# Layer 0's feed-forward: VectorE's side jobs and ScalarE's first raw weight pieces placed elsewhere in the loop

## The diff under test

The jobs stay the same, and their places in the instruction streams move. The down weights are scaled batch by batch: the first ahead of the loop, the second in tile 1, chunk 2; the down product waits for the batch it needs. The normalisation of tile 2 goes to tile 0, chunk 0, that of tile 3 to tile 1, chunk 2, and the statistics of tile 3 from tile 0, chunk 3 to tile 1, chunk 0. Layer 1's statistics no longer follow the addition of the down product at once; those of tiles 0 and 1 come at chunk 2 of tiles 2 and 3, and those of tile 2 at chunk 4 of tile 3. Layer 1's first two normalisations come at chunk 2 of tile 3. ScalarE takes raw pieces 0 and 1 behind the silus of chunks 1 and 2, no longer ahead of the first silu.

```diff
--- before.py
+++ after.py
@@ -417,7 +417,7 @@
             for L in range(2):
                 s = S[L]
                 if L:
-                    sp.wait_ge(w_conv, 2)
+                    sp.wait_ge(w_conv, 1 + B)
                     sp.dma_start(rope[:, 0, :], rope_cos).then_inc(rope_in, 16)
                     sp.dma_start(rope[:, 1, :], rope_sin).then_inc(rope_in, 16)
                 def store_parts(n):
@@ -803,9 +803,8 @@
                 s = S[L]
                 if n == 0:
                     pe.wait_ge(s["y_add"], 2 * NTILE)
-                    if L == 0:
-                        pe.wait_ge(w_conv, 2)
-                if L == 0:
+                if L == 0:
+                    pe.wait_ge(w_conv, 2 + n // 2)
                     pe.wait_ge(s["gmul"], gate_use(0, n, C0 - 1) + 1)
                 else:
                     pe.wait_ge(s["g_parts"], C1 * (n + 1))
@@ -1030,6 +1029,8 @@
                                        scale=sgu[:, 0, c:c + 1]).then_inc(s["sil"], 1)
                         if c == TURN_IN_AT + 1 and n + 1 < NTILE:
                             features(L, "f", n + 1, 2)
+                        if n == 0 and c in (TURN_IN_AT + 1, TURN_IN_AT + 2):
+                            ternary_input(c - TURN_IN_AT - 1)
                         if piece_at(n, c) is not None and piece_at(n, c) + 2 < TERN:
                             ternary_input(piece_at(n, c) + 2)
                     else:
@@ -1075,9 +1076,6 @@
                 features(L, "f", 0, 2)
                 if L:
                     hidden_high(0)
-                if L == 0:
-                    ternary_input(0)
-                    ternary_input(1)
                 if L == 0:
                     act.wait_ge(s_in, 32)
                 for n in range(NTILE):
@@ -1348,15 +1346,12 @@
                 if L == 0:
                     dve.wait_ge(s_in, 32)
 
-                    def down_weights():
-
-                        for b in range(B):
-                            own.step(dve.tensor_tensor(gsd[:, b, :], sdb[:, 0, :], gb[:, 0, b, :], ALU.mult))
-                        for b in range(B):
-                            ins = dve.scalar_tensor_tensor(out=wd0[b], in0=draw[:, :, :], scalar=-128.0,
-                                                           in1=gsd[:, b, :].unsqueeze(1).to_broadcast([P, C0, D]),
-                                                           op0=ALU.add, op1=ALU.mult)
-                        ins.then_inc(w_conv, 1)
+                    def down_weights(b):
+
+                        own.step(dve.tensor_tensor(gsd[:, b, :], sdb[:, 0, :], gb[:, 0, b, :], ALU.mult))
+                        dve.scalar_tensor_tensor(out=wd0[b], in0=draw[:, :, :], scalar=-128.0,
+                                                 in1=gsd[:, b, :].unsqueeze(1).to_broadcast([P, C0, D]),
+                                                 op0=ALU.add, op1=ALU.mult).then_inc(w_conv, 1)
 
                     def ternary_scale(i):
 
@@ -1382,10 +1377,18 @@
                             dve.wait_ge(s["d_mm"], 2 * n + j + 1)
                             r = xres[:, KT * n + 2 * j:KT * n + 2 * j + 2, :].rearrange("p t d -> p (t d)")
                             dve.tensor_tensor(r, ps[:, 6 + j, :], r, ALU.add).then_inc(s["d_add"], 1)
+
+                    def next_statistics(n):
+
                         dve.wait_ge(s["d_add"], 2 * (n + 1))
-                        if n < NTILE - 1:
-                            statistics(n)
-
+                        statistics(n)
+
+                    def next_input(n):
+
+                        dve.wait_ge(s["f_tr"], NTILE - 1 + n)
+                        normalise(S[1], "p", n)
+
+                    down_weights(0)
                     for n in range(NTILE):
                         for c in range(C0):
                             m_ = C0 * n + c
@@ -1398,22 +1401,26 @@
                             if piece_at(n, c) is not None:
                                 ternary_scale(piece_at(n, c))
                                 ternary_limits(piece_at(n, c))
-                            if m_ == 2:
-                                down_weights()
-                            if m_ == 3:
+                            if n == 0 and c == 0:
+                                normalise(s, "f", EARLY)
+                            if n == 1 and c == 0:
                                 statistics(OWN_UNIT)
-                            if c == 4 and n + 2 < NTILE:
-                                normalise(s, "f", n + 2)
-                            if n == NTILE - 1 and c >= C0 - 2:
-
-                                m = c - (C0 - 2)
-                                dve.wait_ge(s["f_tr"], NTILE - 1 + m)
-                                normalise(S[1], "p", m)
+                            if n == 1 and c == DOWN_AT:
+                                normalise(s, "f", OWN_UNIT)
+                                down_weights(1)
+                            if n >= 2 and c == DOWN_AT:
+                                next_statistics(n - 2)
+                            if n == NTILE - 1 and c == DOWN_AT:
+                                next_input(0)
+                                next_input(1)
                             if c == DOWN_AT + 1 and n >= 1:
                                 add_down(n - 1)
+                            if n == NTILE - 1 and c == DOWN_AT + 2:
+                                next_statistics(n - 1)
                     normalise(S[1], "p", 2)
                     split(1, 0)
                     add_down(NTILE - 1)
+                    dve.wait_ge(s["d_add"], 2 * NTILE)
                 else:
                     def gated_low(m):
                         high, low = gp[m // C1 % 2]
```

## The computation

```python
h = _layernorm(x, axis=-1) * (1 + cb) + sb
x = x + gb * _L0_ffn_ref(h, ...)          # layer 0
...
def _L0_ffn_ref(x, wq_gate, s_gate, wq_up, s_up, wq_down, s_down):   # 256 -> 704 -> 256
    W = (wq.astype(jnp.float32) - ZERO_POINT) * scale[:, None]       # in _qlinear
    gate = jax.nn.silu(_qlinear(x, wq_gate, s_gate))
    up = _qlinear(x, wq_up, s_up)
    return _qlinear(gate * up, wq_down, s_down)
...
def ternary_quant(w_fp32, g=64):          # weights of layer 1's feed-forward
    w_g = w_fp32.astype(jnp.bfloat16).reshape(-1, g)
    scale = jnp.clip(jnp.mean(jnp.abs(w_g), axis=-1, keepdims=True), 1e-08, None)
    q = jnp.clip(jnp.round(w_g / scale), -1, 1)
```

## Where the time went without the edit

| what | value |
|---|---|
| time, median of 3 runs | 997.92 us (997.05 to 999.11) |
| profiled execution | 996.87 us |
| its span | 995.1 us |
| granted TensorE clock, mean | 0.939 |
| TensorE busy, of the span | 889.6 us (89%) |
| VectorE busy | 737.6 us (74%) |
| ScalarE busy | 479.3 us (48%) |
| GpSimd busy | 299.3 us (30%) |
| TensorE in 363 to 412 us | 35.65 us of 49.00, clock 0.90 |
| TensorE in 412 to 455 us | 37.68 us of 43.00, clock 0.96 |
| TensorE in 455 to 495 us | 36.47 us of 40.00, clock 1.00 |
| TensorE in 495 to 525 us | 26.37 us of 30.00, clock 0.94 |

### Its profile

One profiled execution on the slowest core, in us unless ns is written; L12 is line 12 of the kernel. 1 busy time (PEld: TensorE's weight loads), 2 busy tenths in 40 slices (PEclk: granted clock), 3 DMA queues, 4 the chain that ended last, 5 costly groups with the idle time before them and its releaser, 6 DMA issues. The chain is left out here.

```text
span 995.1 us, 17810 instructions
## 1 busy us (share of the span) xinstructions
PE 889.6 (89%) x5081; PEld 460.3 (46%) x5086; DVE 737.6 (74%) x1820; ACT 479.3 (48%) x702; POOL 299.3 (30%) x456
## 2 busy tenths in 40 slices
PE   5998999999999987879889659999999999978895
PEld 3662333333445453536446323333343334657775
DVE  6649998898885457562648789989888893586764
ACT  2531666666664633122123413666666666465442
POOL 1330222212122104543715521211222113134355
PEclk9985999999998998999999857999999999999998
DMA  8395554235501141000001532011110000000001
GB/s 301 108 215 85 60 66 57 40 36 64 64 1 34 68 148 43 1 0 1 0 1 41 119 80 41 9 35 42 42 40 19 22 1 2 1 0 1 22 22 43
DMA packets 44663, 49.12 MB, mean 49 GB/s; under 512 B 8240, under 2 KB 38080, under 8 KB 44352
## 3 DMA queue, kind: packets, MB, share of 16 engines
q1 hardware_dynamic: 44608, 48.41, 23.1%
HBM read 35.66 MB, written 12.33 MB: 48 GB/s over the span
## 5 line engine op out<-in xcount | busy, mean ns | idle before, releaser
L992 ACT ACTIVATE shared<-ps 128x1024 f32<-128x1024 f32 (+3 forms) x384 | 297.5, 811 | 178.7 <-PE ps L683 176.5
L667 PE MATMUL ps<-ks_a,qs_a 96*128 96x512 bf16 (+3 forms) x768 | 234.1, 356 | 22.7 <-ACT vall_a L978 9.8
L1208 DVE TENSOR_REDUCE mraw<-ps 128x1 f32<-128x512 f32 (+2 forms) x352 | 227.6, 680 | 14.6 <-PE ps L667 6.4
L1529 POOL TENSOR_SCALAR_AFFINE_SELECT shared<-shared 128x256 f32<-128x256 f32 x256 | 102.7, 408 | 435.9 <-ACT shared L992 432.6
L683 PE MATMUL ps<-qs_a,ks_a 99*128 99x512 bf16 (+3 forms) x768 | 182.0, 331 | 0.8 <-ACT shared L992 0.4
L701 PE MATMUL ps<-shared,vbuf 128*32 128x512 f32 (+3 forms) x1536 | 164.3, 501 | 0.8
L667 PEld LDWEIGHTS ps<-ks_a,qs_a 96*128 96x128 bf16 x768 | 69.3, 100 | 200.6 <-DVE mraw L1208 95.3
L1205 DVE CUSTOM_DVE_ANT_0 ps<-ps,causal 128x384 f32<-128x384 f32 (+1 forms) x256 | 152.4, 651 | 7.3 <-PE ps L667 5.2
L782 PE MATMUL ps<-hT,qs_a 128*128 128x512 f32 x192 | 92.6, 633 | 16.6 <-DVE shared L1395 16.4
L683 PEld LDWEIGHTS ps<-qs_a,ks_a 99*128 99x128 bf16 x768 | 65.6, 99 | 64.9 <-ACT shared L992 36.5
L786 PE MATMUL ps<-hp,gu1r 128*128 128x512 f32 x256 | 64.0, 403 | 12.4 <-DVE qs_a L1449 12.3
(11 more groups left out here) (166 smaller groups left out, 1080.9 us busy)
## 6 DMA issues: line engine op xcount, KB each, us to landing
qs_a<-q_parts SPq DMA_DIRECT2D x96, 128.0 KB, 3.8
ks_a<-k_parts SPq DMA_DIRECT2D x48, 128.0 KB, 5.8
q_parts<-shared SPq DMA_DIRECT2D x16, 192.0 KB, 2.8
q_parts<-attn_a SPq DMA_DIRECT2D x16, 192.0 KB, 2.8
xres<-in_x SPq DMA_DIRECT2D x4, 512.0 KB, 8.5
ks_a<-in_guT SPq DMA_DIRECT2D x1, 2048.0 KB, 7.6
out<-xres SPq DMA_DIRECT2D x4, 512.0 KB, 3.0
k_parts<-shared SPq DMA_DIRECT2D x4, 384.0 KB, 7.0
```

What stands on the lines that cost most here:

```text
L667: mm = pe.matmul(ps[:, bank, n * j:n * (j + 1)], qs[0:M_ROW, slot, half, h, P * q:P * (q + 1)], ks[0:M_ROW, slot, 0 if L else h, at:at + n ...
L992: act.activation(prob[:, k % RING, 2 * pair:2 * pair + 2, 0:TILE - off], ps[:, 4 + 2 * pair:6 + 2 * pair, 0:TILE - off], ACT.Exp).then_inc ...
L1208: dve.tensor_reduce(mraw[:, int(kind == "tail"), heads[0]:heads[-1] + 1, half * KT + q], ps[:, bank, 0:m * len(heads)].rearrange("p (h k) ...
L1529: pool.affine_select(out=v, in_=v, compare_op=ALU.is_ge, fill=0.0, base=0, pattern=[[0, 2], [1, P]], channel_multiplier=-1).then_inc(s["dg ...
```

## A guess before measuring

TensorE was taken to set the pace: 23.8 us of waits plus 6.5 us of slow matmuls plus nearly 1 us for statistics, less 2 us, about 29 us saved, giving 969 us, range 962 to 981.

## On the chip

Run time went down by 3.5%.

| | time, median | ratio to before |
|---|---|---|
| before | 998.34 us (997.05 to 999.11, 4 runs) | |
| changed | 962.78 us (962.26 to 965.94, 4 runs) | 0.9653 (95% interval 0.9637 to 0.9670) |

The changed kernel is faster by 35.6 us in the medians. The profiled executions took 996.87 and 963.30 us, with spans of 995.1 and 961.6 us, so the traces account for 33.5 us.

A forecast was written before the change was run, and what follows sets the result against it.

The forecast's parts named there:

- The waits: TensorE in layer 0's feed-forward: 16.4 us for gatings, 5.4 us ahead of transposes, 2.0 us at the end, all removed.
- The first wait put down to ScalarE: First gating wait, 3 us: ScalarE takes two raw pieces before its first silu; the change puts them behind silus 1 and 2.
- Room under the down product: Tile 0's down product, 10.52 us, covers about 10 us of moved jobs; TensorE's next group gives 3.6 us more slack.
- Slower matmuls: Gate/up matmuls behind some waits run slower: four stretches at about 1.6 us, 6.5 us saved as an estimate.
- The two small corrections: In the stage: nearly 1 us gained from statistics moved at the end, less 2 us for gatings delayed by GpSimd's pieces.
- The rival fall to a lower clock: Stage without gaps not granted full clock: groups 43 us and down products 21 us longer, about 1038 us; slower given 0.02.

## Looking back

### Why the prediction was right, and which term was too small

**The main cause.** The kernel got 35.6 us faster (998.34 to 962.78 us, ratio 0.9653 with an interval of 0.9637 to 0.9670) because TensorE, which sets the pace in layer 0's feed-forward, no longer waits for VectorE there: eight waits of 1.9 to 3.6 us, 23.85 us together, went to nothing, and with them 10.3 us that TensorE had lost around them, about 8 us of it to a lower granted clock. VectorE's jobs did not shrink. From the first gate/up matmul to layer 1's first projection it was busy for 92.6 us and had been for 83.9 us. Most of the jobs now lie where TensorE has 10.5 us of down product to run that need no gating, and so they cost nothing. The exceptions also lie in free time: half of the weight build runs ahead of the first silu, and one normalisation behind the first gating, where GpSimd is idle and it takes 1.37 us instead of the 4.02 us of its old place. Moved back alone to their old places in the changed kernel, layer 1's statistics cost the stage 11.9 us, the two normalisations 11.2 us, the statistics of tile 3 6.4 us and the building of the down weights 5.5 us.

**The waits: right.** The prediction took 16.4 us of waits for the gating, 5.4 us ahead of the transposes and 2.0 us for layer 1's first tile, and let all of them go. In the trace after, none of the three is left; the only wait of TensorE's matmuls in the stage is one of 1.6 us for ScalarE, which was there before.

**The first wait put down to ScalarE: right, and small.** With ScalarE's two raw pieces put back ahead of the first silu, one wait of 2.78 us and 2.0 us of slower matmuls returned, 4.75 us in the stage, in a kernel of 970.51 us. The pieces' own work, 2.2 us, is about half of the 4.2 us by which the first silu came later: ScalarE had first waited for their transfer, with the silu behind them in its order. With ScalarE's part alone changed on the old kernel the time was 991.94 us, 5.5 us less than the old kernel's 997.48 us.

**Room under the down product: right.** The prediction asked whether the fullest down product, tile 0's, with a normalisation, half of the weight build and a ternary piece under it, has room, and counted about 10 us of jobs against 10.5 us and 3.6 us of slack. In the trace after, the second half of the build ends at 410.3 us, 3.1 us past the end of that down product, and TensorE's next eight matmuls had started at 407.01 us without a wait, since they need only an earlier gating.

**Slower matmuls: the term that was too small.** The prediction took four stretches of slow gate/up matmuls at 1.6 us, 6.5 us. What TensorE lost beside its waits was 10.3 us. Stretches of the trace before (length, TensorE's busy time, clock, DMA share, GB/s), the last one from layer 1's first transposes to the last down product:

```profile
373.46:382.20 8.74, 8.69 (x17) 0.84 0.00 0
...
389.60:394.90 5.30, 5.30 (x9) 0.68 0.53 198
398.45:402.10 3.65, 3.65 (x8) 1.00 0.00 0
406.62:415.30 8.68, 8.68 (x18) 0.80 0.00 0
...
440.22:445.60 5.38, 5.38 (x8) 0.68 0.00 0
480.28:491.00 10.72, 10.64 (x24) 1.00 0.00 1
514.00:524.30 10.30, 8.67 (x28) 0.83 0.01 2
```

Busy time multiplied by the share of the clock that was missing gives, as an estimate, 1.4, 1.7, 1.7 and 1.7 us for the four slow gate/up stretches: 6.5 us, so what the prediction counted was sized right. It left out two things. Behind the last wait layer 1's transposes and first projection also ran at less than the full clock, about 1.5 us. And some 2 us were lost at the full clock, because each wait breaks the stream. A group of eight gate/up matmuls lasts 3.60 us but the next work starts 3.43 us after its start, and this overlap of about 0.16 us is lost ahead of each of the eight waits, 1.3 us together. Right behind a wait a group is some 0.1 us longer even at clock 1.00 (3.70 us at 398.45 us). A ninth, short stop hides in the 24 matmuls at 480.28 us, which took 10.91 us where 10.46 us is the full pace; the weight load inside them waited for a gating:

```profile
487.49 0.30 PEld L782 LDWEIGHTS ps<-hT,qs_a 128*128 128x128 f32 x2 [0.91 <-DVE shared L1395]
```

The price of one wait is uneven. With layer 1's statistics put back, eight matmuls behind a wait of 3.35 us took 6.68 us. In the kernel before they took 5.40 us behind a wait of 3.52 us and 3.70 us behind one of 3.23 us, and with only ScalarE's part changed 3.70 us behind 3.52 us; 3.60 us is the full pace. Why one wait is followed by a lower clock and another of the same length is not, stays open.

A mean clock of 0.68 is a stretch partly at 1.2 GHz and partly at 2.4 GHz. The Trainium skill ("TensorE: Matmul & The Clock Gate", "What's actually happening") describes these two levels and says that the choice follows how busy the array has recently been, and the traces agree: with layer 1's statistics put back the first 3.6 us behind the wait of 3.35 us were granted 0.50, and after the change, with TensorE busy almost without a break, the clock was 1.00 in all four stretches of the stage.

**The two small corrections: both wrong, and they nearly cancelled.** 2 us had been set aside for gatings made late by GpSimd's pieces. VectorE did wait once for GpSimd, 1.02 us, but no gating came late enough for TensorE to notice. Nearly 1 us had been added for the statistics at the end; nothing beyond the 2.0 us wait already counted was found there. Without both, the sum is 23.85 + 10.3 = 34.2 us, which is what the stage lost. The 10.3 us is the remainder of that subtraction; counted one by one, its parts come to about 10. Outside the stage the changed kernel's trace is 0.7 us longer, which leaves the 33.5 us of the two traces. That the two wrong corrections offset each other was luck, and the forecast of 969 us was still 6 us too high, just inside its range of 962 to 981 us.

**The rival fall to a lower clock: did not come.** The prediction's strongest way to end slower was that a stage without gaps is granted less than the full clock, for about 1038 us; the stage was granted 1.00 throughout.

**What stays open.** The medians differ by 35.6 us and the two traces by 33.5 us, and the runs of each kernel spread over 2 to 4 us. The part behind the stage, which none of the put-backs touches, took 471.0 us in the changed kernel, 473.5 us with ScalarE's pieces put back and 473.0 us with the normalisations put back. These differences of about 2 us are not explained. Layer 1's first two normalisations were not put back alone, so their share, 2.00 us of wait and about 1.6 us behind it, is read from the trace before and not shown by a run of its own.

### What to carry to other kernels

Where one engine sets the pace and another hands its buffers back, look for the stretch in which the pacing engine needs nothing from the other, here 10.5 us of down product, and put the other's side jobs there; the engine that does more work in all can still cost less. Price a wait of TensorE at its length plus what the clock takes behind it and what the break in the stream costs, here 10.3 us on top of 23.85 us. Do not add up single put-backs: five of them came to 39.7 us here for a gain of 34.2 us.

### What the runs showed of the hardware beyond that

One VectorE instruction of 4 elements a partition took 5.24 us, where the same one took 0.17 us at another time. It started just behind a GpSimd memset and ended with it (timeline of all engines, changed kernel):

```profile
465.47 5.21 POOL L1551 MEMSET ks_a<- 32x6144 f32 x1
465.48 5.24 DVE L1091 TENSOR_SCALAR rstd<-rs_t 128x4 int32<-128x4 int32 x1
```

It cost nothing because it lay under a down product; between two gatings it would have made one late by about 5 us, as an estimate from these rows. The same sharing shows in the normalisation of one tile in the changed kernel: 1.37 us while GpSimd was idle, 4.03 us while it worked on a ternary piece (VectorE's timeline):

```profile
369.28 1.37 DVE L1114 TENSOR_SCALAR xn<-xres,mv,rstd 128x256 f32<-128x256 f32 x4
...
403.27 4.03 DVE L1114 TENSOR_SCALAR xn<-xres,mv,rstd 128x256 f32<-128x256 f32 x4
```

The Trainium skill ("SBUF — State Buffer", "Who interferes with whom") says that VectorE's tensor_scalar, in its two-port mode, and GpSimd share one port pair, and that the one that issues first holds it for its whole instruction while the other is blocked. These rows agree: the 5.24 us ended with the memset.
